# Second expert weights resident in SBUF and addressed by register, first weights streamed per block

**Trace summary.** How to read it: one execution, slowest core, us unless ns; L and a number is a source line. 1 busy time by engine, 2 the same in 40 slices (tenths; PEclk the granted TensorE clock), 3 DMA queues, 4 the chain that set the end, 5 groups by cost and what they waited for, 6 DMA issues and landing times.

```text
span 441.5 us, 7578 instructions
## 1 busy us (share of the span) xinstructions
PE 392.9 (89%) x2050; PEld 272.3 (62%) x2050; DVE 244.3 (55%) x1115; ACT 127.0 (29%) x340; POOL 126.3 (29%) x134
## 2 busy tenths in 40 slices
PE   2999999999999999999998976799999999989500
PEld 1444444544545545445486854799999999989500
DVE  4770176274472571763779769444444444776622
ACT  1000210210301202103131331365666666645300
POOL 2000000002764042060062433000000067777773
PEclk9999999999999999999999979899999999999955
DMA  8999999999999888788740895599899999999932
GB/s 316 400 398 422 422 427 426 425 427 427 405 334 332 287 300 311 278 318 299 274 154 15 263 396 190 170 311 293 288 316 304 303 393 402 402 395 396 317 97 59
DMA packets 51933, 140.09 MB, mean 317 GB/s; under 512 B 6977, under 2 KB 15682, under 8 KB 42690
## 3 DMA queue, kind: packets, MB, share of 16 engines
q1 hardware_dynamic: 38306, 114.08, 69.9%
q10 hardware_dynamic: 9504, 17.31, 11.0%
q0 software_dynamic: 4096, 8.40, 5.5%
HBM read 116.16 MB, written 23.59 MB: 317 GB/s over the span
## 4 chain that ended last, share of the span: by engine, by line
PE 79%; DMA 9%; DVE 5%; POOL 3%; issue 2%; POOLq 0%; SPq 0%; ACTq 0%; ACT 0%; DVEq 0%
PE acc L718 38%; PE bank L849 12%; PE bank L859 11%; PE acc L726 7%; PE acc L803 3%; PE bank L842 3%; DMA adj_sb<-w_experts 3%; POOL adj_sb L331 2%; DMA wb<-w_experts 2%; PE bank L747 2%; DMA adj_sb<-adj_t 2%; PE bank L735 2%; PE bank L741 1%; DMA expert_rows<-z_sb 1%; DMA xb<-dispatched_rows 1%
## 5 line engine op out<-in xcount | busy, mean ns | idle before, releaser
L718 PE MATMUL acc<-adj_sb,z_sb 128*128 128x512 f32 x384 | 169.8, 595 | 0.6 <-DVE wc L487 0.6
L321 POOL DMA_INDIRECT dispatched_rows<-rows_sb,slot_of x64 | 62.8, 981 | 208.9 <-DMA dispatched_rows<-zeros 104.7
L718 PEld LDWEIGHTS acc<-adj_sb,z_sb 128*128 128x128 f32 x384 | 71.0, 190 | 80.6 <-issue 80.6
L331 POOL DMA_INDIRECT adj_sb<-expert_rows,slot_of x64 | 61.3, 958 | 100.2 <-DMA expert_rows<-z_sb 80.9
L690 DVE COPY z_sb<-bank 128x128 f32<-128x128 f32 x128 | 37.3, 291 | 58.6 <-PE bank L859 58.2
L412 ACT ACTIVATE hid_t<-bank,adj_sb 128x128 f32<-128x128 f32 x120 | 37.5, 363 | 26.2 <-PE bank L849 25.8
L672 DVE COPY xb_t<-bank 128x128 f32<-128x128 f32 x128 | 35.9, 281 | 5.0 <-PE bank L842 4.7
L849 PE MATMUL bank<-xb_t,adj_sb 128*128 128x128 f32 x240 | 37.4, 278 | 1.4 <-DMA adj_sb<-w_experts 1.2
L842 PE MATMUL bank<-cst,xb 128*128 128x128 f32 x128 | 35.3, 276 | 3.3 <-DMA xb<-dispatched_rows 3.3
L726 PE MATMUL acc<-adj_sb,z_sb 128*128 128x512 f32 x64 | 29.9, 630 | 8.5 <-DMA adj_sb<-adj_t 8.5
L859 PE MATMUL bank<-adj_sb,hid_t 128*128 128x128 f32 x240 | 37.0, 276 | 0.0
(11 more groups left out here) (126 smaller groups left out, 446.9 us busy)
## 6 DMA issues: line engine op xcount, KB each, us to landing
adj_sb<-adj_t SPq DMA_DIRECT2D x56, 1024.0 KB, 11.5
adj_sb<-w_experts SPq DMA_DIRECT2D x60, 257.0 KB, 5.7
wb<-w_experts SPq DMA_DIRECT2D x44, 257.0 KB, 4.9
xb<-dispatched_rows ACTq DMA_DIRECT2D x33, 256.0 KB
expert_rows<-z_sb ACTq DMA_DIRECT2D x33, 256.0 KB
dispatched_rows<-zeros SPq DMA_DIRECT2D x8, 1024.0 KB, 18.9
adj_sb<-adj_tail SPq DMA_DIRECT2D x8, 1024.0 KB, 4.7
zeros<-w_experts SPq DMA_DIRECT2D x12, 257.0 KB, 7.3
```

What stands on the lines that cost most here:

```text
L321: pool.indirect_dma_start(out=rows_dram[:, :], out_offset=bass.IndirectOffsetOnAxis(ap=slot_of[:, k, t:t + 1], axis=0), in_=rows_sb[:, t, ...
L331: pool.indirect_dma_start(out=pairs_sb[:, k, t, :], out_offset=None, in_=y_dram[0:written * QUAD * P, :], in_offset=bass.IndirectOffsetOnA ...
L718: last = pe.matmul(bank_acc[:, :], z_sb[:, c, :], adj_sb[:, s, i, :], start=(c == 0), stop=(c == TILES - 1))
```

**Timings so far.**

| | us |
|---|---|
| median of 3 runs | 442.31 |
| lowest and highest | 440.37, 442.32 |
| profiled execution, its own time | 443.38 |
| its span | 441.5 |
| PE busy | 392.9 (89%) |
| VectorE busy | 244.3 (55%) |
| ScalarE busy | 127.0 (29%) |
| GpSimd busy | 126.3 (29%) |
| moved by DMA | 140.09 MB, mean 317 GB/s |
| granted PE clock, mean | 0.963 |

**Computes.**

```python
x = x + adj @ (layernorm(x) @ W.T + b)              # x 4096x128, adj 4096x4096
h = layernorm(x)
logits = h @ Wr + br                                # 4096x64
top, idx = top_k(logits, 2); gates = softmax(top)
for e in range(64):                                 # W1[e] 128x256, W2[e] 256x128
    y = relu(h @ W1[e] + b1[e]) @ W2[e] + b2[e]
    out = out + combine[:, e:e+1] * y               # combine holds the two gates of each node
return x + out
```

**Patch.** The combined weight tensor is split in two. w1_experts has the first weights and the bias of each expert (132,096 bytes); w2_experts has all second weights, laid out by partition. All of w2_experts (8.4 MB) is loaded once, in eight transfers, into adj_sb, each as soon as PE is through with the slot. SyncE issues four of them before the first weights, then eight loads of first weights, then the other four, then the rest. PE waits for all eight before its first second-layer matmul, and looks up the experts of the next eight blocks itself, once every eight blocks, by a register load from SBUF; the second-layer matmuls read their moving operand at an address made from that register. The loads of first weights for blocks from 32 on wait for the block that had the same home, 32 blocks earlier, and these turns are a hardware loop on SyncE. The gathered rows go to rows_sb, combine and combine_t and no longer to adj_sb.

```diff
-        wb = sb("wb", [P, WB_SLOTS, WCOLS])
+        wb = sb("wb", [P, WB_HOMES * W1COLS])
...
+        w2_sb = adj_sb[:, :, :, :].rearrange("p s c n -> p (s c n)").rearrange("p (e f d) -> p e f d", f=HID // P, d=D)
...
+        pair_homes = [(rows_flat, t) for t in range(16)] + [(combine_flat, t) for t in range(8)] + [(combine_t_flat, t) for t in range(8)]
...
+            def load_w2(s):
+                per = E // SLOTS
+                sp.wait_ge(adj_used, SLOTS * WHOLE + s + 1)
+                sp.dma_start(w2_sb[:, s * per:(s + 1) * per, :, :].rearrange("p e f d -> p (e f d)"),
+                             w2_experts[:, s * per * W2COLS:(s + 1) * per * W2COLS]).then_inc(w2_in[s], 16)
...
-                    if n >= TURN:
-                        sp.wait_ge(y_done, min(1 + 3 * (n - TURN) // 2, n - LEAD))
-                    sp.dma_start(weights(m, 0, WCOLS), w_experts[bass.ds(experts[m % LOOKUP], 1), :, :].rearrange(
+                    if not isinstance(n, int) or n >= TURN:
+                        sp.wait_ge(y_done, n - TURN + 1)
+                    sp.dma_start(weights(m, 0, W1COLS), w1_experts[bass.ds(experts[m % LOOKUP], 1), :, :].rearrange(
...
+            for s in range(SLOTS // 2):
+                load_w2(s)
             sp.wait_ge(experts_known, 1)
             sp.wait_ge(rows_zeroed, 16 * 9)
-            sp.wait_ge(adj_used, SLOTS * WHOLE + SLOTS // 2)
-            load_turn(0)
+            load_w1(0, 0, EARLY)
+            for s in range(SLOTS // 2, SLOTS):
+                load_w2(s)
+            load_w1(0, EARLY, TURN)
             sp.wait_ge(experts_known, 2)
-            for i in range(1, TURNS):
-                load_turn(i)
+            with sp.Fori(1, TURNS) as i:
+                load_w1(i, 0, TURN)
...
+            def look_up(i, m):
+                _, found = nc.values_load_multi_w_load_instructions(
+                    expert_row[0:1, bass.ds(TURN * i + m, LOOKUP)], engines=[mybir.EngineType.PE], min_val=0, max_val=E - 1,
+                    skip_runtime_bounds_check_because="VectorE compares them with E as it makes them")
+                for u in range(LOOKUP):
+                    experts[m + u] = found[u]
...
             def second_layer(i, m):
                 n = TURN * i + m
+                if m % LOOKUP == 0:
+                    look_up(i, m)
                 pe.wait_ge(hid_ready, n + 1)
...
-                    last = pe.matmul(bank[4 + m % 2][:, 0:D], hid_t[:, m % 2, f, :], weights(m, HID + f * D, HID + (f + 1) * D),
+                    last = pe.matmul(bank[4 + m % 2][:, 0:D], hid_t[:, m % 2, f, :],
+                                     w2_sb[:, bass.ds(experts[m], 1), f, :].rearrange("p o d -> p (o d)"),
                                      start=(f == 0), stop=(f == HID // P - 1))
...
             first_layer(0, 0)
+            for s in range(SLOTS):
+                pe.wait_ge(w2_in[s], 16)
             expert_turn(0, False)
```

More of the change, by code:

```diff
@@ L38 @@
 TURN = 32
-LEAD = 10
 YRING = 16
@@ L43 @@
 QUADS = YRING // QUAD
-WB_SLOTS = 11
 LOOKUP = 8
@@ L48 @@
 ROWS = LOADS * QUAD * P
-WCOLS = HID + HID // P * D + HID // P
+W1COLS = HID + HID // P
+W2COLS = HID // P * D
+WB_HOMES = 21
+EARLY = 8
 C_ID, C_TRI, C_IOTA, C_BLK = 0, P, 2 * P, 2 * P + E
@@ L69, with gnn_moe @@
 assert BLOCKS == 128 and BLOCKS % TURN == 0
-def gnn_moe(nc, x, adj_t, adj_tail, w_t, w_last, b, w_router, b_router, w_experts, b2, consts, out):
+def gnn_moe(nc, x, adj_t, adj_tail, w_t, w_last, b, w_router, b_router, w1_experts, w2_experts, b2, consts, out):
     F32, BF16 = mybir.dt.float32, mybir.dt.bfloat16
@@ L178, in gnn_moe, with pair_of @@
         y_sb = z_sb
[L181 to L186, removed]
-            (z_sb[:, YRING:TILES, :].rearrange("p t d -> p (t d)"), i) for i in range(in_h)]
-        assert len(homes) == TURN
+        w2_sb = adj_sb[:, :, :, :].rearrange("p s c n -> p (s c n)").rearrange("p (e f d) -> p e f d", f=HID // P, d=D)
+        in_zeros, in_h = 16 * D // W1COLS, TURN - WB_HOMES - 16 * D // W1COLS
+        homes = [(wb[:, :], i) for i in range(WB_HOMES)] + [(zeros[:, :], i) for i in range(in_zeros)] + [
+            (z_sb[:, YRING:TILES, :].rearrange("p t d -> p (t d)"), i) for i in range(in_h)]
+        assert len(homes) == TURN and in_h * W1COLS <= (TILES - YRING) * D
+        combine_flat = combine[:, :, :].rearrange("p t e -> p (t e)")
+        combine_t_flat = combine_t[:, :, :].rearrange("p q n -> p (q n)")
+        rows_flat = rows_sb[:, :, :].rearrange("p t d -> p (t d)")
+        pair_homes = [(rows_flat, t) for t in range(16)] + [(combine_flat, t) for t in range(8)] + [(combine_t_flat, t) for t in range(8)]
+        def pair_of(t, k):
+            home, at = pair_homes[t]
+            return home[:, (K * at + k) * D:(K * at + k + 1) * D]
         def weights(m, a, b):
             home, at = homes[m]
-            return home[:, at * WCOLS + a:at * WCOLS + b]
+            return home[:, at * W1COLS + a:at * W1COLS + b]
         tail_sb = adj_sb[:, :, :, :].rearrange("p s c n -> p s (c n)").rearrange("p s (c n) -> p s c n", n=TAIL * P)
@@ L223, in gnn_moe @@
         wb_in = [sem(f"wb_in{s}") for s in range(TURN)]
+        w2_in = [sem(f"w2_in{s}") for s in range(SLOTS)]
         xbt_done, xbt_copied, hid_done, hid_ready = sem("xbt_done"), sem("xbt_copied"), sem("hid_done"), sem("hid_ready")
@@ L282, in store, with load_w1 @@
                 sp.dma_start(ov[:, ts, :], x_sb[:, ts, :]).then_inc(stored, 16)
-            def load_turn(i):
-                for m in range(TURN):
+            def load_w2(s):
[3 more added lines that the diff above has]
+                             w2_experts[:, s * per * W2COLS:(s + 1) * per * W2COLS]).then_inc(w2_in[s], 16)
+            def load_w1(i, a, b):
+                for m in range(a, b):
                     n = TURN * i + m
@@ L290, in load_turn @@
                             skip_runtime_bounds_check_because="VectorE compares them with E as it makes them")
-                    if n == TURN - in_h:
+                    if isinstance(n, int) and n == TURN - in_h:
                         sp.wait_ge(adj_used, SLOTS * (WHOLE + 1))
-                    if n >= TURN:
-                        sp.wait_ge(y_done, min(1 + 3 * (n - TURN) // 2, n - LEAD))
-                    sp.dma_start(weights(m, 0, WCOLS), w_experts[bass.ds(experts[m % LOOKUP], 1), :, :].rearrange(
+                    if not isinstance(n, int) or n >= TURN:
+                        sp.wait_ge(y_done, n - TURN + 1)
+                    sp.dma_start(weights(m, 0, W1COLS), w1_experts[bass.ds(experts[m % LOOKUP], 1), :, :].rearrange(
                         "o p c -> p (o c)")).then_inc(wb_in[m], 16)
+            for s in range(SLOTS // 2):
+                load_w2(s)
             sp.wait_ge(experts_known, 1)
             sp.wait_ge(rows_zeroed, 16 * 9)
-            sp.wait_ge(adj_used, SLOTS * WHOLE + SLOTS // 2)
-            load_turn(0)
+            load_w1(0, 0, EARLY)
+            for s in range(SLOTS // 2, SLOTS):
+                load_w2(s)
+            load_w1(0, EARLY, TURN)
             sp.wait_ge(experts_known, 2)
-            for i in range(1, TURNS):
-                load_turn(i)
+            with sp.Fori(1, TURNS) as i:
+                load_w1(i, 0, TURN)
             for t, tiles in STORES:
@@ L331, in _ @@
                     pool.indirect_dma_start(
-                        out=pairs_sb[:, k, t, :], out_offset=None, in_=y_dram[0:written * QUAD * P, :],
+                        out=pair_of(t, k), out_offset=None, in_=y_dram[0:written * QUAD * P, :],
                         in_offset=bass.IndirectOffsetOnAxis(ap=slot_of[:, k, t:t + 1], axis=0)).then_inc(pairs_in[t], 16)
@@ L413, in relu_turn @@
                             hid_t[:, m % 2, f, :], bank[2 + m % 2][:, f * P:(f + 1) * P], ACT.Relu,
-                            bias=weights(m, WCOLS - HID // P + f, WCOLS - HID // P + f + 1))
+                            bias=weights(m, HID + f, HID + f + 1))
                     last_f.then_inc(hid_ready, 1)
@@ L699, in finish @@
                         dve.wait_ge(f_step, K * t + 1)
-                    dve.scalar_tensor_tensor(x_sb[:, t, :], pairs_sb[:, k, t, :], gates[:, k, t:t + 1], x_sb[:, t, :],
+                    dve.scalar_tensor_tensor(x_sb[:, t, :], pair_of(t, k), gates[:, k, t:t + 1], x_sb[:, t, :],
                                              ALU.mult, ALU.add).then_inc(f_step, 1)
@@ L851, in first_layer @@
                 last.then_inc(hid_done, 1)
+            experts = {}
+            def look_up(i, m):
[4 more added lines that the diff above has]
+                    experts[m + u] = found[u]
             def second_layer(i, m):
                 n = TURN * i + m
+                if m % LOOKUP == 0:
+                    look_up(i, m)
                 pe.wait_ge(hid_ready, n + 1)
@@ L892 @@
     w1 = np.asarray(L0_ffn_W1)
-    w2 = np.asarray(L0_ffn_W2).reshape(E, HID // P, P, D).transpose(0, 2, 1, 3).reshape(E, P, HID // P * D)
```

(3 more changed lines are left out.)

**Effect.** The kernel now needs 0.72% more time.

The changed kernel took 444.47 us (median of 8 runs, 443.71 to 445.94), the kernel before 442.02 us (8 runs, 440.37 to 442.41). The ratio is 1.0072, 95% interval 1.0054 to 1.0091: slower by 0.5 to 0.9%. Blocks are counted from 0 here, so the first tile's gathers need the store that holds block 64; what was written ahead of the runs also calls it block 65.

The account below looks back on a forecast made before the run. The prediction took the end to be set by GpSimd's gathers after a store lands, with PE's pace counting only up to block 65. It summed 442.3 + 3.2 (lookups) - 1.9 (earlier store) = 443.6 us, range 438.5 to 449.5.

Parts of the forecast that it names:

- The end is the landing of a store plus the gathers: Expert stage: the end is the landing of the store holding block 65, plus some 81 us of GpSimd gathers, plus 6.4 us.
- Nine lookups on PE leave 0.35 us exposed each: PE, up to block 65: a lookup every eight blocks, partly hidden by queued matmuls, adds 3.2 us in all.
- the slow tail of the range: PE: register arithmetic for each addressed matmul adds a tenth of a us on 66 blocks, 6.6 us, giving 450 us.
- The store lands 1.9 us sooner: Store ahead of the gathers: with half the stage's weight bytes, its 5.2 us from issue to GpSimd's release shortens by 1.9 us.
- PE did not wait for the weight loads: Expert stage: PE did not wait for the removed half of the weight bytes, so only the store gains.
- The stage starts as before: Ahead of the expert stage: 8.4 MB of second weights fit where DMA idles (share 0.08, 225 to 240 us), without delay.

Follow-up runs that it names:

- the kernel with one address for each lookup: Changed kernel, all sixteen lookups kept, but only the first block after each reads at a register address, the other seven at fixed ones: 442.28 us, ratio 1.0011.

**Why the time rose by 0.7%.**

The main cause: PE had no slack, and the change put work of its sequencer (register loads and address arithmetic, which PE's instruction stream carries beside the matmuls) between its matmuls, and a part of it was not hidden. Sixty blocks before the point that sets the end took 65.19 us in both traces of the changed kernel and 61.2 us in both of the kernel before, 4.0 us more. With the lookups taken out and the addresses fixed, everything else kept, the slowdown was gone (440.23 us against 441.24, ratio 0.9991, interval 0.9968 to 1.0014; the changed kernel has 1.0072, and 1.0060 in a repeat).

Point by point, against the forecast of 443.6 us (442.3 + 3.2 - 1.9), measured 444.47 from 442.02:

- *The end is the landing of a store plus the gathers.* Right, and shown: from the start of the first of the 64 gathers to that of the last went 80.9 to 82.4 us in every trace, and 2.3 us more of PE work in the last 32 blocks alone left the time as it was (440.28 us against 440.23 without it). One detail was off: the store that counts is the next one, with block 68, because the first two gathers are done after 2.2 us and GpSimd then stands still for 2.0 to 3.8 us.
- *Nine lookups on PE leave 0.35 us exposed each, 3.2 us in all, and nothing else slows PE.* The lookup was right in kind and generous in size; as the whole of what is added it was too small. Seven lookups in the 60 blocks cost 2.0 to 2.2 us of the 4.0. Inside a turn of 32 blocks a lookup lengthened its block by some 0.25 us (by 0.08 in one case), though the register load lasts 0.597 us, so more than half was hidden. The two at the head of a turn cost 0.4 and 0.5 us.
- *Register arithmetic was left to the slow tail of the range (a tenth of a us a block, 6.6 us).* This is the term that the sum lacked. Two register operations of 46 ns a block, made anew for each block, cost 1.75 to 2.0 us over 60 blocks, 0.06 to 0.08 us in every second one, a third of the price in that tail. With eight addresses computed once and kept, 60 blocks took 61.19 us. That the split between the two costs is known only to 0.3 us is due to the single trace of the kernel with one address for each lookup, in which PE also waited 0.27 us for ScalarE.
- *The store lands 1.9 us sooner.* The traces bear it out at the store that counts (5.42 and 5.48 us before, 3.53 and 3.56 us changed). It is not the halved load alone: in kernels with halved loads whose PE kept the old pace the same stretch took 3.87 to 4.10 us, and 5.32 in one. In the time it is not resolved: halving the loads of the kernel before with nothing else changed gave 440.53 us against 441.24, ratio 0.9994 (0.9971 to 1.0016).
- *PE did not wait for the weight loads.* Right up to block 67. Behind it the kernel before did wait (64.5 and 64.8 us for 60 blocks, 60.9 with half the load), but there the gathers set the end, so the change won nothing by it.
- *The stage starts as before.* In one trace yes, in the other no. From PE's last run of the adjacency product to the third store, with block 8, went 45.0 and 45.1 us before, 45.0 and 47.3 us changed, 1.0 us more on average. In the slower trace PE's granted clock was at the lower of its levels, 1.2 GHz, from 277 to 283 us (0.50, against 0.72 on average over the same window in the other three). The kernel with one address for each lookup had such a slow start too, 47.0 us with 0.52. The seven traces without repeated lookups in these blocks took 44.0 to 45.4 us. Whether the lookups bring the low clock, which one of their three traces did not have, or chance does, is open.

The sum from the traces, averaged over two of each kernel: 4.0 for the 60 blocks, less 1.9 for the landing, plus 1.0 for the start, less 0.2 behind the third gather, is 2.9 us. The medians differ by 2.5 us in the first comparison and by 3.5 in the repeat. The forecast's total came within 0.9 us of the measured one, but the rise that it forecast, 1.3 us, is about half of the measured one. That it came so near is in part luck: the missing arithmetic was partly made up by a price for a single lookup that was too high.

The Trainium skill ("TensorE: Matmul & The Clock Gate", "Architectural detail: the array is 16× 32×32, not 1× 128×128") gives TensorE an engine queue of 64 that can pull weight loads ahead of matmuls in flight. Read as hiding a register load as well, which the page does not say, it would have the lookups cost nothing. The trace bears out a part of that: weight loads start late by 0.18 us behind a lookup and by 0.59 at the head of a turn, where the register load lasts 0.597. No run here shows the depth of the queue.

**What to carry to other kernels.**

Before work is put on an engine that runs back to back, price its sequencer's work too: register loads, and arithmetic that each operand address repeats. Compute an address once and keep it where it does not change. Here it changes with every lookup, so the kernel with eight kept addresses measures the cost and is no remedy for it. And taking bytes off a transfer pays only where the end hangs on it: here at one store, and not at the later loads for which PE did wait.

**What was not expected of the hardware.**

- A second-layer matmul that reads at an address held in a register costs no more than one at a fixed address: 60 blocks in 61.19 us either way. Two 46 ns register operations in front cost 0.03 us a block on average (1.75 to 2.0 us over 60).
- Busy time does not show this loss: 206 matmuls in 24 us of the changed kernel read 23.93 us busy, and 218 in the kernel before read 24.00, at the same granted clock.
- The landing of a 256 KB store went along with the DMA traffic between its issue and the third gather. At a mean DMA share of 1.04 and 1.05 (as the view prints it) the gather came 5.4 and 5.5 us after the issue, at 0.97 after 5.3, at 0.94 and 0.95 after 4.1, and at 0.82 to 0.90 after 3.5 to 4.3 us. The ten traces show that the two go together and not which makes the other.
